# The last batch's root on ScalarE, W2 loaded behind the gathers, the ninth expert copy made on chip, and small loads issued from ScalarE

### What does this kernel compute?

```python
xn = layernorm(x)                      # x: 8 batches x 512 tokens x 128
# attention, 8 heads of 16, softmax over the keys
q, k, v = xn @ Wq + bq, xn @ Wk + bk, xn @ Wv + bv
attn = softmax(q @ k.T / sqrt(16))
out = attn @ v1 - lam * (attn @ v2)    # v1, v2: the first and the second four heads' values
s = (0.2 * (layernorm(out) * ln_w + ln_b)) @ Wo + bo
# feed-forward: expert h and expert h + 1, h from the token's first two values
h = mod(int(xn[:, 0] + xn[:, 1]), 8)
y = 0.5 * sum(relu(xn @ W1[e] + b1[e]) @ W2[e] + b2[e] for e in (h, (h + 1) % 8))
result = x + s * silu(y)
```

### What does the change do?

- The W2 loads: two are issued at the start, the other six are issued after the second gather has landed; each has its own semaphore. The ninth copies of W1 and W2 (expert 0 again, behind expert 7) are no longer loaded but copied on the chip by ScalarE.
- The ten small loads and the three fills of the ones rows move from SyncE's queue to ScalarE's.
- The seven extra tiles begin 1.4 schedule units later. Their transposed copies (`turn_tile`) and their bias products (`bias_z`) move from VectorE to ScalarE; `z` has a place for each of the seven tiles, in the memory of `oT`.
- For the last batch, the reciprocal root of the output normalization is no longer GpSimd's add and power but a square root on ScalarE, in two halves, and a reciprocal on VectorE; a small square root ahead of it loads its table.

```diff
-W1_LAST_AT = -47.9
-SMALL_AT = 1.33
-ONES_AT = 3
-FFN_FIRST = 7.0
+W2_FIRST = 2
+W2_AT = 1.3
+NINTH_AT = 16.3
+SMALL_AT = -45.1
+ONES_AT = -45.09
+FFN_FIRST = 8.4
-STATIC_FIRST = 26.2
-FFN_PACE = 6.9
+STATIC_FIRST = 27.6
+FFN_PACE = 6.85
-PAIR_AT = (16, 17, 18)
+PAIR_AT = (20, 21, 22)
...
-    at(W1_LAST_AT, "load_w1_last")
+    at(W2_AT, "load_w2")
+    at(NINTH_AT, "copy_ninth")
+    at(16 * (2 * B - 1) + LAG + 20.1, "load_sqrt")
...
+        at(t + DX - 1, "bias_z", f)
...
-        z = sb("z", [P, 2, D])
+        z = oT[:, :, :].rearrange("p a n -> p (a n)").rearrange("p (f d) -> p f d", d=D)
...
-            for e in range(EXP + 1):
-                sp.dma_start(w2_tab[:, e, :, :], w2[e % EXP].rearrange("(c p) n -> p c n", p=P)).then_inc(w2_loaded, 16)
+            def load_w2(f):
+
+                e = (f + 2) % EXP
+                sp.dma_start(w2_tab[:, e, :, :], w2[e].rearrange("(c p) n -> p c n", p=P)).then_inc(w2_loaded[f], 16)
+
+            for f in range(W2_FIRST):
+                load_w2(f)
...
-                elif kind == "load_w1_last":
-                    sp.dma_start(tab[:, EXP, T_W1:T_W1 + FF], w1[0]).then_inc(expert_loaded, 16)
...
+                elif kind == "load_w2":
+                    sp.wait_ge(tile_loaded[1], 16)
+                    for f in range(W2_FIRST, EXP):
+                        load_w2(f)
...
+                elif kind == "load_small":
+                    act.dma_start(lams[:, 0, :], row(lq1).to_broadcast([P, HD])).then_inc(lam_dots, 16)
...
+                elif kind == "ones":
+                    act.wait_ge(dve_consts, 1)
+                    for slot_b in range(STK):
+                        act.dma_start(ks[MAX_ROW:KROWS, slot_b, :, :],
+                                     ones_bf[:, :].unsqueeze(1).to_broadcast([PARTS, HEADS, S])).then_inc(ones_stacked, 16)
+                elif kind == "copy_ninth":
+                    act.wait_ge(expert_loaded, 16 * 2)
+                    a.activation(table[:, EXP * TW + T_W1:EXP * TW + T_W1 + FF], table[:, T_W1:T_W1 + FF],
+                                 ACT.Copy).then_inc(ninth_ready, 1)
+                    act.wait_ge(w2_loaded[EXP - 2], 16)
+                    a.activation(w2_sb[:, EXP * FF:(EXP + 1) * FF], w2_sb[:, 0:FF], ACT.Copy).then_inc(ninth_ready, 1)
...
+                elif kind == "load_sqrt":
+                    act.wait_ge(dve_consts, 1)
+                    a.activation(warm[:, :], eps[:, :], ACT.Sqrt)
+                elif kind == "norm_o" and s[1] == B - 1:
+                    for half in range(HALVES):
+                        c, n = tokens_of(("norm_o", B - 1, half))
+                        act.wait_ge(stats_o_ready, B + half)
+                        a.activation(std_o[:, c:c + n], mv_o[:, c:c + n, 1], ACT.Sqrt,
+                                     bias=eps[:, 0:1]).then_inc(std_o_ready, 1)
...
+                elif kind == "turn_tile" and s[1] < NX:
+                    f = s[1]
+                    act.wait_ge(shared_filled, fills[s])
+                    if f >= 2:
+                        act.wait_ge(shared_filled, fills[("hidden", f - 2, 0)])
+                    a.activation(xsT[:, f % 2, :], shared[:, 0:P], ACT.Copy).then_inc(xsT_ready, 1)
+                elif kind == "bias_z":
+                    f = s[1]
+                    if f == 0:
+                        act.wait_ge(edges_ready, 1)
+                        act.wait_ge(table_ready, 1)
+                    o = (f + 1) * TW + T_B2
+                    a.activation(z[:, f, :], table[:, o:o + D], ACT.Copy, scale=of_edge[:, f:f + 1]).then_inc(z_biased, 1)
...
-                    dve.wait_ge(rstd_o_ready, b + 1)
+                    dve.wait_ge(std_o_ready, half + 1)
+                    link(v.reciprocal(rstd_o[:, c:c + n], std_o[:, c:c + n]))
...
-                    if f == 0:
-                        pe.wait_ge(w2_loaded, 16 * (EXP + 1))
+                    if f < NX:
+                        pe.wait_ge(w2_loaded[f], 16)
+                    if kind == "down_first" and f == NX:
+                        pe.wait_ge(ninth_ready, 2)
+                        pe.wait_ge(w2_loaded[EXP - 1], 16)
```

More of the change, by code:

```diff
@@ L287, in gated_attention_moe @@
         rstd_o = sb("rstd_o", [P, C])
+        std_o = sb("std_o", [P, C])
+        eps = sb("eps", [P, 1])
+        warm = sb("warm", [P, 1])
         zT = sb("zT", [P, S])
@@ L370, in gated_attention_moe @@
         expert_loaded = sem("expert_loaded")
-        w2_loaded = sem("w2_loaded")
+        w2_loaded = [sem(f"w2_loaded{f}") for f in range(EXP)]
+        ninth_ready = sem("ninth_ready")
         shift_ready = sem("shift_ready")
@@ L412, in gated_attention_moe @@
         rstd_o_ready = sem("rstd_o_ready")
+        std_o_ready = sem("std_o_ready")
         zT_ready = sem("zT_ready")
@@ L427, in gated_attention_moe @@
         z_ready = sem("z_ready")
-        z_stored = [sem(f"z_stored{i}") for i in range(2)]
+        z_stored = sem("z_stored")
+        z_biased = sem("z_biased")
+        edges_ready = sem("edges_ready")
         y_init = [sem(f"y_init{i}") for i in range(YB)]
@@ L532, in _ @@
                                  xn[:, C * b:C * b + C, :]).then_inc(xn_stored, 16)
[L533 to L537, removed]
                 elif kind == "turn_max":
@@ L550, in _ @@
                     sp.wait_ge(z_ready, f + 1)
-                    sp.dma_start(init_rows[EXP + P * f:EXP + P * (f + 1), :], z[:, f % 2, :]).then_inc(z_stored[f % 2], 16)
+                    sp.dma_start(init_rows[EXP + P * f:EXP + P * (f + 1), :], z[:, f, :]).then_inc(z_stored, 16)
                 elif kind == "load_pair":
@@ L555, in _ @@
                         sp.wait_ge(texp_ready, 1)
-                        sp.wait_ge(expert_loaded, 16 * 3)
+                        sp.wait_ge(ninth_ready, 1)
                         sp.wait_ge(table_ready, 1)
@@ L652, in _ @@
                                     ALU.subtract).then_inc(low_ready, 1)
-                elif kind == "norm_o":
+                elif kind == "norm_o" and s[1] < B - 1:
                     b = s[1]
@@ L664, in _ @@
                         pool.wait_ge(b2_stored, 16)
-                        for i in range(2):
-                            pool.wait_ge(z_stored[i], 16 * len(range(i, NX, 2)))
+                        pool.wait_ge(z_stored, 16 * NX)
                     if tile >= YB:
@@ L701, in _ @@
                     last.then_inc(qk_folded, 1)
+                elif kind == "load_small":
+                    act.dma_start(lams[:, 0, :], row(lq1).to_broadcast([P, HD])).then_inc(lam_dots, 16)
+                    act.dma_start(lams[:, 1, :], row(lq2).to_broadcast([P, HD])).then_inc(lam_dots, 16)
+                    act.dma_start(lams[:, 2, :], row(lk1).to_broadcast([P, HD])).then_inc(lam_dots, 16)
+                    act.dma_start(lams[:, 3, :], row(lk2).to_broadcast([P, HD])).then_inc(lam_dots, 16)
+                    act.dma_start(wv_sb[:, :], wv).then_inc(small_loaded, 16)
+                    act.dma_start(bv_sb[:, :], row(bv).to_broadcast([P, D])).then_inc(small_loaded, 16)
+                    act.dma_start(wo_sb[:, :], wo).then_inc(small_loaded, 16)
+                    act.dma_start(bo_sb[:, :], row(bo).to_broadcast([P, D])).then_inc(small_loaded, 16)
+                    act.dma_start(lnw_sb[:, :], ln_w.rearrange("(p a) -> p a", a=1)).then_inc(small_loaded, 16)
+                    act.dma_start(lnb_sb[:, :], ln_b.rearrange("(p a) -> p a", a=1)).then_inc(small_loaded, 16)
+                elif kind == "ones":
[9 more added lines that the diff above has]
+                    a.activation(w2_sb[:, EXP * FF:(EXP + 1) * FF], w2_sb[:, 0:FF], ACT.Copy).then_inc(ninth_ready, 1)
                 elif kind == "bias_copy":
@@ L756, in _ @@
                         act.wait_ge(shared_filled, fills[("turn_o", grp - 2)])
+                    else:
+                        act.wait_ge(z_stored, 16 * NX)
                     a.activation(oT[:, grp % 2, :], pv_bank[:, :], ACT.Copy).then_inc(o_copied, 1)
+                elif kind == "load_sqrt":
[7 more added lines that the diff above has]
+                                     bias=eps[:, 0:1]).then_inc(std_o_ready, 1)
                 elif kind == "turn_z":
@@ L771, in _ @@
                         if f < NX:
-                            o = (f + 2) * TW + T_B1 + c
+                            o = (f + 2) % EXP * TW + T_B1 + c
                             bias = table[:, o:o + 1]
@@ L797, in _ @@
             v.memset(ones_bf[:, :], 1.0)
+            v.memset(eps[:, :], EPS)
             v.memset(zeros, 0.0)
@@ L911, in find_extras @@
                 link(v.scalar_tensor_tensor(uses_extra[:, :], group_x, 1.0, inside[:, :], ALU.is_equal, ALU.mult))
-                link(v.tensor_tensor(uses_extra[:, :], uses_extra[:, :], of_edge[:, :], ALU.add))
+                v.tensor_tensor(uses_extra[:, :], uses_extra[:, :], of_edge[:, :], ALU.add).then_inc(edges_ready, 1)
+                dve.wait_ge(edges_ready, 1)
```

(25 more changed lines are left out.)

### Where does the old version spend its time?

The page is one execution under the profiler, slowest core; times in us unless marked ns, Lnnn a source line. Parts: engine busy times, 40 slices in busy tenths (PEclk is TensorE's granted clock), DMA queues, the critical chain, the costliest instruction groups (busy, mean ns, idle before and its releaser), DMA issues.

```text
span 429.1 us, 8381 instructions
## 1 busy us (share of the span) xinstructions
PE 387.0 (90%) x2575; PEld 246.1 (57%) x2576; DVE 302.3 (70%) x804; ACT 260.6 (61%) x647; POOL 153.5 (36%) x190
## 2 busy tenths in 40 slices
PE   4883979999999999999998999999999999999971
PEld 1341758556676667556665667656656666663320
DVE  6794988666687666767686657866686767677862
ACT  3670426566667666467766767566666776676760
POOL 6743202343226342443334421552542333400101
PEclk9996899999999999999999999999999999999996
DMA  7995372126404731253504530354244150206820
GB/s 271 329 290 157 83 250 66 32 100 190 139 12 146 212 135 24 75 159 84 194 11 143 162 133 18 130 159 145 66 140 167 20 202 12 84 12 207 269 98 24
DMA packets 37618, 55.28 MB, mean 129 GB/s; under 512 B 6756, under 2 KB 25685, under 8 KB 37575
## 3 DMA queue, kind: packets, MB, share of 16 engines
q1 hardware_dynamic: 33649, 47.83, 33.8%
q0 software_dynamic: 3296, 6.76, 7.8%
q10 hardware_dynamic: 630, 0.16, 0.2%
HBM read 16.12 MB, written 6.75 MB: 53 GB/s over the span
## 4 chain that ended last, share of the span: by engine, by line
PE 72%; DVE 9%; SPq 7%; issue 4%; DMA 3%; ACT 2%; POOL 1%; POOLq 0%; DVEq 0%; ACTq 0%
PE ring L1334 13%; PE ring L1352 13%; PE pv_bank L1268 13%; PE score L1230 12%; PE exp L1255 10%; DVE neg_max L983 4%; SPq L486 3%; PE ring L1192 2%; DMA xs<-xn_rows,inverse 2%; SPq L513 2%; PE ring L1217 2%; PE ring L1276 1%; PE ring L1294 1%; PE ring L1316 1%; SPq L531 1%
## 5 line engine op out<-in xcount | busy, mean ns | idle before, releaser
L983 DVE TENSOR_REDUCE neg_max<-score 128x1 f32<-128x512 f32 x256 | 170.5, 684 | 62.1 <-PE score L1230 60.6
L1230 PE MATMUL score<-ks,qs 96*128 96x512 bf16 x256 | 98.5, 387 | 8.1 <-DVE neg_max L983 7.5
L750 ACT ACTIVATE probs<-exp 128x512 f32<-128x512 f32 x124 | 72.8, 609 | 34.6 <-PE exp L1255 33.9
L1255 PE MATMUL exp<-qs,ks 99*128 99x512 bf16 x244 | 91.8, 380 | 1.5 <-ACT probs L750 1.3
L750 ACT ACTIVATE xin<-exp 128x512 f32<-128x512 f32 x120 | 70.0, 606 | 38.1 <-PE exp L1255 37.6
L777 ACT ACTIVATE hT<-ring,pair 128x128 f32<-128x128 f32 x256 | 73.4, 377 | 25.6 <-PE ring L1334 24.9
L1352 PEld LDWEIGHTS ring<-w_sb,hT 128*128 128x128 f32 x568 | 72.8, 191 | 11.6 <-issue 5.3
L676 POOL DMA_INDIRECT y_rows<-y_sb,inverse x32 | 31.9, 996 | 132.0 <-DVE y_sb L1117 131.1
L1352 PE MATMUL ring<-w_sb,hT 128*128 (+1 forms) x568 | 76.0, 277 | 0.7 <-DVE max_rows L1003 0.7
L1334 PEld LDWEIGHTS ring<-xsT,pair 128*128 128x128 f32 x512 | 65.2, 191 | 13.5 <-issue 8.4
L1334 PE MATMUL ring<-xsT,pair 128*128 128x128 f32 x512 | 69.3, 278 | 1.1 <-issue 1.0
(11 more groups left out here) (187 smaller groups left out, 403.4 us busy)
## 6 DMA issues: line engine op xcount, KB each, us to landing
pair<-table SPq DMA_DIRECT2D x32, 580.0 KB, 4.0
qs<-parts SPq DMA_DIRECT2D x42, 128.0 KB, 2.8
ks<-parts SPq DMA_DIRECT2D x42, 128.0 KB, 3.9
w_sb<-in_L_ffn_W_dram SPq DMA_DIRECT2D x9, 256.0 KB, 6.7
xin<-_attn_hidden_states_dram SPq DMA_DIRECT2D x8, 256.0 KB, 5.3
table<-in_L_ffn_W_dram SPq DMA_DIRECT2D x2, 1024.0 KB, 9.2
xn_rows<-xn SPq DMA_DIRECT2D x8, 256.0 KB, 3.5
table<-_attn_hidden_states_dram SPq DMA_DIRECT2D x8, 256.0 KB, 4.8
```

What stands on the lines that cost most here:

```text
L750: a.activation(prob(n), exp_banks[n][:, :], ACT.Exp, scale=SCALE).then_inc(exp_done, 1)
L983: v.tensor_reduce(neg_max[:, b % 2, col:col + 1], score_bank[n % 2][:, :], AX.X, ALU.max, negate=True).then_inc(max_taken, 1)
L1230: t.matmul(score_bank[n % 2][:, :], qs[0:MAX_ROW, b % STK, hh, c * P:(c + 1) * P], ks[0:MAX_ROW, b % STK, hh, :], start=True, stop=True).t ...
L1255: t.matmul(exp_banks[n][:, :], ks[0:KROWS, b % STK, hh, kc * P:(kc + 1) * P], qs[0:KROWS, b % STK, hh, :], start=True, stop=True).then_inc ...
```

### How long did it take before?

| what | value |
|---|---|
| time, median of 3 | 431.85 us |
| the profiled execution's own time | 430.88 us |
| span of its profile | 429.1 us |
| TensorE (PE) busy | 387.0 us, 90% |
| VectorE (DVE) busy | 302.3 us, 70% |
| ScalarE (ACT) busy | 260.6 us, 61% |
| GpSimd (POOL) busy | 153.5 us, 36% |
| mean granted TensorE clock | 0.979 |

### Did it help?

The kernel now needs 2.4% less time.

The changed kernel takes 421.09 us (median of 8, 420.55 to 422.76), the kernel before 431.92 us in the same comparison. The ratio is 0.9762, with a 95% interval of 0.9742 to 0.9781: 10.3 us less by the ratio, 10.8 by the medians. Among the later runs one execution of 2152.42 us, of the changed kernel with the old feed-forward times, and one of 779.82 us, of the kernel before, are marked slow and stand in no ratio; without the first that variant's median of 424.36 us is 424.27.

The account below looks back on a forecast made before the run. TensorE was taken to bound the steady loop, with waits left in the first 70 us and last 10. Terms of 3.0, 0.6, some 2, 1.0 and 1.0 made 7.6 us, cut to 6.9: 425.0 us, range 421.5 to 428.8.

Parts of the forecast that it names:

- the early terms: Before the end: earlier gather 3.0, one added score product 0.6, faster clock some 2, copies and bias products off VectorE 1.0.
- The end: At the end VectorE waited 1.54 us for GpSimd's power; a root on ScalarE in halves should save 1.0 us.
- The gather: At the start, SyncE's queue freed earlier lets the first gather start near 32.5: up to 3.9 us, 3.0 kept.
- The 0.9: Before the first tile's copy, thirteen small issues hold ScalarE's queue until about 37, taking back about 0.9 us.
- The clock: In 40 to 50 us, granted clock 0.71 loses 2.9 us; a shorter TensorE pause should save some two.
- VectorE's relief: Seven tile copies and seven bias products go to ScalarE where TensorE waits on VectorE: 1.0 us credited.
- The order of the loads and the later tiles: Before the first tile, W2 loads behind the gathers yield 3.0 us, one more score product 0.6.
- one more score product: Ahead of the first tile, one more score product fits on TensorE: 0.6 us.
- The way to be slower: Thirteen issues stretch to 1.47 us, holding ScalarE and the first extra tile until about 49: about 438 us; slower 0.06.

### Why was the prediction right in its direction and too small in its size?

The prediction was 425.0 us, 6.9 less than before, as a sum of 7.6 cut for later waits; measured were 421.1 us and a ratio of 0.9762 (0.9742 to 0.9781), 10.3 us less. The median lies just below the stated range of 421.5 to 428.8, the time by the ratio, 421.6, just inside it. The main cause of the outcome is at the end, not where most of the sum stood: with the last batch's root put back on GpSimd alone, the kernel took 426.4 us, so about half of the gain, 4.6 (by the ratios) to 5.35 us (by the medians), is that one part. That the total came as near as it did is luck: the early terms, 6.6 us in the sum, gave 4.1 in the profiles, and the end, 1.0 in the sum, gave 5.1.

- **The end, forecast at 1.0.** The step compared only how long VectorE waits for the root: 1.54 us before, 0.34 after. That part was about right: from the last exponential product to the end of VectorE's last addition 0.67 us were gained. What it left out is what GpSimd does when its program is over. Its closing drain lasts until 8.5 us behind its last operation; before, that operation was the root, and the drain ended at 428.9, 4.5 us behind SyncE's last step at 424.4. With the root on ScalarE the drain ends at 407.7, long before the program does. One small GpSimd add put late into the changed kernel, whose result nobody reads, cost 4 us. The Trainium skill, VectorE: DVE Perf Modes, section The DRAIN you can't avoid, gives about 12 ns for the drains of the runtime's preamble and postamble, on all five engines. The drains here stand at a line of the kernel's own program; SyncE's took 7 ns, but GpSimd's 8.48 to 10.0 us, so that figure cannot be carried over to it.
- **The gather, forecast to start 3.9 us earlier and to yield 3.0.** The first gather starts 3.65 us and the first tile is turned 2.7 us earlier. The 0.9 was taken off because ScalarE would still be issuing small loads until about 37. It was, until 36.9, but it then stood idle until TensorE was done at 38.1, so that was not the wait. What took the time is the gather itself, 4.9 us from its start to the first tile's turn instead of 4.0. The runs point to the small transfers as the reason: where ScalarE sent them during the gather it took 4.3 to 5.2 us, where SyncE did 4.0 to 4.6, and in the two runs that had it clear of their issues 3.1 (all W2 loads at the start) and 2.8 (only the W2 loads moved). No run moves the small transfers away from the gather alone, so this is not shown.
- **The clock, forecast to give back some 2 us, by a shorter pause of TensorE.** This step failed. In the two profiles compared, the lower level, 1.2 GHz, lasted 10.24 us both times, though TensorE's last pause had shrunk from 5.67 to 1.77 us. Because the tiles now came earlier, TensorE did more of its work in it: 8.38 us of busy time instead of 5.14, of which by estimate half is lost, 1.6 us more. Nor does the fall hang on that pause: it came 0.3 us after the pause had begun, and in the profile with the late GpSimd add, the same program up to the end, at 35.39, while TensorE was still at the products ahead of the pause (the last began at 35.45). The length varies between executions too: 6.83 us there, 6.83 and later another 3.42 with the root put back on GpSimd. With 17 matrix products that nobody reads put into TensorE's gaps the clock stayed at 2.4 GHz and the kernel took 418.8 us, 2.3 to 3.2 less: the gain was there to be had, but a shorter pause did not bring it in these profiles. In the executions that the ratios rest on, the mean granted clock was 0.982 to 0.991 for the changed kernel and 0.972 to 0.983 for the kernel before; how much of that is this stretch and how much the end, where TensorE has little to do, the runs do not tell.
- **VectorE's relief, forecast at 1.0.** With the seven tiles' copies and bias products back on VectorE the kernel took 421.3 us, no measurable difference.
- **The order of the loads and the later tiles, forecast as the gather's 3.0 and 0.6 for one more score product.** The order is a condition, not a source by itself. In the kernel before, the W2 loads moved behind the gathers alone made it 0.54% slower (434.5 us): the tile came 4.8 us earlier, but the extra tiles' stores then stood behind those loads and the small ones in SyncE's queue, and VectorE waited 8.0 us, 0.6 before, for the two places that the results of the extra tiles have. The later times of the extra tiles, which put two more score products into the pause, gave 0.8 us alone, on the edge of the interval, and there too VectorE waited 1.5 us for a place; taking them out of the changed kernel cost 2.0 to 3.3. The change also gives each tile a place of its own and takes the small issues out of SyncE's queue. Seven places were not run alone, and how the early 4.1 us divide among the parts is left open, since the runs do not add up.
- **The way to be slower, 438 us by small issues stretched on ScalarE.** The ten small loads took about 0.45 us each to issue, as on SyncE, not 1.47, and ScalarE was through with all thirteen before the first tile was turned. They are not free, though: with all W2 loads put back at the start the last row store, issued at the same time as before, took 6.33 us to land while they ran from ScalarE, and 4.22 with them back on SyncE (425.8 and 422.7 us). The Trainium skill, DMA: Bandwidth & Descriptors, section Issuing engines are not separate DMA queues, says that transfers of all issuing engines interleave on the same 16 DMA engines; these two runs agree.

### What carries over to other kernels?

Look at what each engine does behind its last operation: an engine with a long closing drain should finish early, and its last small task, even a quick one off the data's path, belongs on another engine. When a load is moved back in an issuing queue, list what now stands behind it, and give the buffers that wait for those transfers enough places first. A shorter pause need not bring the clock back; read the granted clock of the stretch and how busy TensorE will be in it, in more than one execution.

### What did the runs show of the hardware?

GpSimd's closing drain ended 8.5 us behind its last operation in every profile: it took 8.48 us behind an add, and 9.58 and 10.0 us when it was issued together with a power of 1.04 and 1.46 us. The closing drains of the other engines took 0.007 to 1.8 us. GpSimd's drain at the opening line of the kernel before took 0.17 us:

```profile
L1371 POOLq DRAIN  x1: 173/173/173, 0.4 to 0.4; - x1
```

What makes the closing one long no run here shows. It appears in no busy time, and the chain of waits of the kernel before, which ended with VectorE, shows 1.09 us of it. It is found in the instructions of the closing line, and as a wait of 4.6 us of SyncE's queue at that line, which the view puts down to TensorE.

The granted clock fell to its lower level in the changed kernel although the longest pause of TensorE from 31 to 38 us was 1.77 us, and did not fall when the gaps between the score products were filled as well. In three profiles of that program, which differ only at its end, it fell at 36.12, 37.58 and 35.39 us.

Ten small loads and three fills sent from a second queue went with a landing of a 256 KB store in 6.33 us, which took 3.71 and 4.22 us when SyncE issued them behind it.
